# GNN layer on one core: the ReLU as a maximum with zeros in PSUM, and the last tile of every block fetched row by row

## What was changed

The slots whose last tile is fetched by rows are now all eight, where they were six; in the last rounds four, where they were three. SyncE and ScalarE each fetch 64 rows in a block, where they fetched 48; in the last rounds SyncE fetches 64 where it fetched 48. The ReLU of a chunk, a tensor_scalar with the constant 0, becomes a tensor_tensor maximum with a column of zeros in PSUM, broadcast along the row (the first column of the iota, which holds 0).

```diff
-SINGLE = (5, 6, 7, 1, 2, 3)
-SINGLE_LATE = (5, 7, 2)
+SINGLE = (5, 6, 7, 0, 1, 2, 3, 4)
+SINGLE_LATE = (5, 7, 1, 3)
...
                 dve.wait_ge(summed, b * PAIRS + q + 1)
-                dve.tensor_scalar(hidden, hidden, 0.0, None, ALU.max).then_inc(hidden_relued, 1)
+
+                dve.tensor_tensor(hidden, hidden, iota_ps[:, 0:1].to_broadcast([P, tiles_of(b, q) * D]), ALU.max).then_inc(hidden_relued, 1)
```

## The computation

```python
# x (12500,128), src and dst (400000,), dst sorted; edge_attr (400000,64), all float32
h = jnp.maximum(_layernorm(x, axis=-1), 0.0)
m_in = jnp.concatenate([h[src], edge_attr], axis=1)
messages = jax.nn.relu(m_in @ msg_w1 + msg_b1) @ msg_w2 + msg_b2
aggregated = jax.ops.segment_sum(messages, dst, num_segments=12500)
u_in = jnp.concatenate([h, aggregated], axis=1)
out = x + jax.nn.relu(u_in @ upd_w1 + upd_b1) @ upd_w2 + upd_b2
```

## Baseline

| | |
|---|---|
| time, median of 3 (range) | 3881.73 us (3880.79 to 3882.7) |
| profiled execution, its time / its span | 3877.51 us / 3875.8 us |
| GpSimd (POOL) busy | 2917.7 us, 75% |
| TensorE (PE) busy; mean granted clock | 2365.0 us, 61%; 0.741 |
| VectorE (DVE) busy | 1733.2 us, 45% |
| gathers from the table, POOL | 2,959; mean 959 ns, median 944 ns, 940 at the least |
| issue between gathers, POOL | 906.3 us in 2,971 |
| POOL waiting for TensorE's sums | 31.0 us |
| row fetches, SyncE / ScalarE | 5,824 / 5,184 |
| chain that ended last | POOL 46%, issue 23%, PE 13%, DMA 6%, SyncE's queue 5% |
| the addition (L1049), 1,024 elements a partition | 1.22 us |
| the ReLU (L1168), 1,024 elements a partition | 0.71 us |

### Profiler output for the unedited kernel

How to read it: one execution, slowest core, us unless ns; L and a number is a source line. 1 busy time by engine, 2 the same in 40 slices (tenths; PEclk the granted TensorE clock), 3 DMA queues, 4 the chain that set the end, 5 groups by cost and what they waited for, 6 DMA issues and landing times.

```text
span 3875.8 us, 55762 instructions
## 1 busy us (share of the span) xinstructions
PE 2365.0 (61%) x10696; PEld 2042.0 (53%) x10696; DVE 1733.2 (45%) x1991; ACT 138.5 (4%) x258; POOL 2917.7 (75%) x3047
## 2 busy tenths in 40 slices
PE   6576655656566666566556655655566666565665
PEld 4565545555455555555555545545555555555555
DVE  6665534434444434443444444443444444454444
ACT  6310000000000000000000000000000000000000
POOL 7777767777777777777777777777777777777776
PEclk9787777677777777777776777777776677777767
DMA  8333333322322322233232232222223223333322
GB/s 233 91 87 88 95 75 81 85 79 79 87 79 79 87 79 80 81 84 79 79 86 79 79 87 79 79 87 80 79 79 88 79 79 92 97 109 110 113 82 68
DMA packets 174198, 342.86 MB, mean 88 GB/s; under 512 B 83543, under 2 KB 95623, under 8 KB 173515
## 3 DMA queue, kind: packets, MB, share of 16 engines
q0 software_dynamic: 97248, 199.36, 19.9%
q1 hardware_dynamic: 57877, 125.02, 10.3%
q10 hardware_dynamic: 18774, 15.81, 1.6%
HBM read 327.11 MB, written 12.81 MB: 88 GB/s over the span
## 4 chain that ended last, share of the span: by engine, by line
POOL 46%; issue 23%; PE 13%; DMA 6%; SPq 5%; DVE 4%; ACT 1%; ACTq 0%; POOLq 0%; DVEq 0%
POOL x_all L472 23%; POOL rows L472 23%; PE pre L558 7%; PE seg L611 4%; SPq L359 3%; DMA rows<-table,index 3%; DMA x_all<-table,index 2%; DVE rows L1049 1%; DMA attrs<-in_attr 1%; DVE x_all L1049 1%; SPq L355 1%; ACT rows L830 1%; PE spare L656 1%; PE pre L579 0%; DVE space L1089 0%
## 5 line engine op out<-in xcount | busy, mean ns | idle before, releaser
L558 PE MATMUL pre<-w_attr_sb,attrs 128*128 128x256 f32 x3126 | 1284.3, 580 | 1386.5 <-DVE rows L1049 665.3
L472 POOL DMA_INDIRECT x_all<-table,index x1493 | 1431.4, 959 | 455.4 <-issue 447.2
L472 POOL DMA_INDIRECT rows<-table,index x1466 | 1406.3, 959 | 457.8 <-issue 435.0
L558 PEld LDWEIGHTS pre<-w_attr_sb,attrs 128*128 128x128 f32 x3126 | 869.6, 292 | 1608.4 <-DVE rows L1049 675.2
L1049 DVE TENSOR_TENSOR x_all<-pre,x_all 128x1024 f32<-128x1024 f32 x192 | 235.0, 1224 | 944.6 <-DMA x_all<-table,index 763.5
L1049 DVE TENSOR_TENSOR rows<-pre,rows 128x1024 f32<-128x1024 f32 x189 | 231.0, 1222 | 938.3 <-DMA rows<-table,index 813.2
L611 PEld LDWEIGHTS seg<-space,rows 128*128 128x128 f32 x3178 | 464.6, 224 | 26.6 <-DVE rows L1168 4.0
L611 PEld LDWEIGHTS seg<-space,x_all 128*128 128x128 f32 x3072 | 457.2, 227 | 21.2
L611 PE MATMUL seg<-space,rows 128*128 128x80 f32 x3178 | 444.1, 301 | 5.0 <-DVE rows L1168 3.6
L1103 DVE TENSOR_REDUCE h_space<-space 128x240 f32<-128x1920 f32 x130 | 438.4, 3372 | 0.0
L611 PE MATMUL seg<-space,x_all 128*128 128x80 f32 x3072 | 435.4, 304 | 0.0
(11 more groups left out here) (84 smaller groups left out, 557.7 us busy)
## 6 DMA issues: line engine op xcount, KB each, us to landing
attrs<-in_attr SPq DMA_DIRECT2D x130, 768.0 KB
x_all<-table SPq DMA_DIRECT2D x3008, 0.5 KB
rows<-table SPq DMA_DIRECT2D x2816, 0.5 KB
rows<-table ACTq DMA_DIRECT2D x2688, 0.5 KB
x_all<-table ACTq DMA_DIRECT2D x2496, 0.5 KB
x_all<-table,index POOLq DMA_INDIRECT x1493, 2.5
rows<-table,index POOLq DMA_INDIRECT x1466
table<-rows SPq DMA_DIRECT2D x20, 224.0 KB
```

The costliest lines, as they stand in the source:

```text
L472: pool.indirect_dma_start(slot_rows(j)[:, t, :], None, source, bass.IndirectOffsetOnAxis(index[0:EDGES, j, t:t + 1], 0))\
L558: return pe.matmul(columns(j, q, PAIR)[:, two * 2 * D:(two + 1) * 2 * D], attrs[:, j % 2, start:start + EDGES], w_attr_sb[:, :], start=Tru ...
```

## Timing with the edit

The edit cost 3.0% of the run time.

The changed kernel takes 3999.1 us (3996.45 to 4001.41, 8 runs) beside 3882.22 us before (3879.13 to 3884.51, 8 runs): ratio 1.0302, 95% interval 1.0291 to 1.0313. It is slower by 117 us.

A forecast was written before the change was run, and what follows sets the result against it. The prediction took GpSimd's gathers to bound the kernel: 3882 less 82 us (44 for stretching, 38 for thirty gathers) plus a 68 us stall is 3868, and 2 us or more of jitter gives 3870 us, range 3843 to 3900.

The forecast's parts named there:

- Taking away the stretched gathers, 44 us: GpSimd's gathers that meet the old ReLU are stretched; the new ReLU should take away 2,929 x 15 ns = 44 us.
- Thirty gathers less: Two more slots fetched by rows in rounds 1 to 14 and two late ones save 30 x 1.26 = 38 us.
- A stall of some 68 us more ahead of block 16: Blocks 4 to 14 each delay the attributes by 6.2 us on SyncE, so GpSimd stalls some 68 us more.
- That SyncE's longer block, about 28.0 us, fits within the 28.7 us of GpSimd's gathers: Mid-kernel, SyncE's idle time takes 6.2 us more of row fetches, barely: about 28.0 us against 23 gathers x 1.247 = 28.7.
- the idle time that it read as 8.6 us: In the middle of the kernel SyncE stands idle 8.6 us of a block before the next edge attributes.
- The 2 us added to the sum for SyncE's jitter: Jitter of a SyncE without slack was to take 2 us or more on top of 3868.
- The danger named: SyncE's block comes to 29 us, 0.3 us over GpSimd's in 110 blocks: 33 us, 3901 us; chance of slower 0.25.
- those 18.7 us: At 480 us TensorE waits 18.7 us for its attributes, read as SyncE running without a pause behind GpSimd.

## Review

### Why the prediction was wrong

The main cause: every fetch of a single row goes through one and the same DMA engine, which took 4.3 of them per us beside its share of the gathers, and the change raised them from 96 to 128 in a block (24 tiles of 128 edges, worked through in three chunks). At 4.32 per us 128 need 29.6 us, and GpSimd needs only 28.7 for the block's gathers. A queue of some 19 row fetches stood behind SyncE and another behind ScalarE, and that engine's sixteenth of every gather came late: the addition that needs it began 8 to 11 us after the issue of the chunk's last gather, where it had been 1.7 to 2.7 (medians). GpSimd, allowed to be three chunks ahead, waited for the sums: a block took 30.0 us. With ScalarE's row fetches left out, and SyncE's issue kept as it was, the addition began after 1.7 us, a block took 28.5 us, and the kernel 3870.7 us for 3999.1.

- **Taking away the stretched gathers, 44 us: right.** With the new ReLU alone the kernel took 3842.6 us for 3881.1, 38 us less, and the mean gather fell from 959 to 947 ns. The Trainium skill, "SBUF — State Buffer", section "Who interferes with whom", says that tensor_scalar can enter a mode in which VectorE holds the port pair that it shares with GpSimd, and that tensor_tensor has no such mode, though with both inputs in SBUF it gets in the way of GpSimd's reads (here one stands in PSUM). The trace agrees: 238 of the 258 gathers above 960 ns overlapped the old ReLU, and with the new one 7 of 2,959 were that long, none beside the ReLU.
- **Thirty gathers less (two more slots in each of 14 rounds, not one, and two late ones), 38 us: right as a saving of GpSimd's own time** (busy and issue fell from 3744 to 3649 us together with the stretching), but it was not the time that came to bound the block.
- **A stall of some 68 us more ahead of block 16, from which GpSimd may be only three chunks ahead: right in mechanism, somewhat small.** SyncE, with 64 rows to issue in a block, sends the attributes 27.8 us apart where it was 21.4, and GpSimd's lead ends in stalls of 82.7 and 9.6 us, where the longest wait had been 9.0: some 82 us more. With no row queue at all, ScalarE's fetches left out, it was still 72.3 us, so this part is SyncE's time.
- **That SyncE's longer block, about 28.0 us, fits within the 28.7 us of GpSimd's gathers, so that the rows cost nothing more once the start is over: this is the step that failed.** It counted the time in which SyncE issues the fetches, and that was right (25.0 us for 64; the idle time that it read as 8.6 us is 8.3, which changes nothing). It didn't ask what carries them out. The steady part was forecast at GpSimd's own 28.7 us a block and came to 30.0: 1.3 us in the 82 blocks from 881 to 3340 us is 106 us of the 129 between the forecast 3870 and the measured 3999; the stall at the start, 82 us for 68, is another 14. The 2 us added to the sum for SyncE's jitter rest on no row, and no run measured them.
- **The danger named, that SyncE's own block comes to 29 us and bounds the kernel to the end, 3901 us: the wrong resource.** The block was longer because of landings, and SyncE itself stood waiting before half of the attribute loads (up to 5.3 us), for sums that were late themselves.

The parts don't add up: the rows alone cost 130 us (4011.5 us), the ReLU alone gives 38, and together they cost 117, not 92. Beside the full set of rows the new ReLU is worth only 12 us. That the block is then set by landings, which shorter gathers do not hasten, fits this and was not tested by itself.

The trace of the kernel before held the sign. From 300 to 480 us SyncE and ScalarE fetch rows without a pause; from 380 to 470 the rows already went at 4.27 per us with 25 and 26 waiting, and around there a gather landed as late as 14.8 us after its issue, where 2.5 is usual. The chain of waits has an attribute load issued at 479.54 us that took 18.7 us to land. The prediction read those 18.7 us as SyncE being late, but the load had been issued: 120 of its 128 large packets had begun by 484.1 us, and the last 8 only from 493.1 to 497.1. It was one DMA engine that was late. Against 4.3 per us, 128 rows in 28.7 us ask for 4.46.

What stays open: by what rule that engine shares itself among its queues. With all three standing, it began one gather packet for some six row packets, one every 1.3 us, where GpSimd issues a gather every 1.25 us; that alone lets the gathers' share fall behind, but why it is six wasn't tried. Nor was it tried whether 112 rows a block (3.9 per us) would still have gone without a queue, or 128 from SyncE's queue alone.

### What to carry to other kernels

Before moving work from a busy queue to many small DMAs, count the DMAs per us on the engine that serves them, and look in the trace for a stretch where they already run without a pause: its rate is the limit beside that much other traffic, and the landing times in it are the price. Making such a DMA smaller need not help (4 bytes for 512 gave nothing back here), and every large transfer that has a share on that engine lands late with it. Savings on an engine that has slack in a closed loop (gather, land, sum, allow the next gather) need not add to what other parts cost; measure the parts one by one, as here the one that gives 38 us was hidden under the one that costs 130.

### What the runs showed of the hardware

- Single-row DMAs from SyncE and ScalarE together, standing in a queue beside the gathers, went at 4.27 to 4.32 per us; at 3.27 per us they stood in no queue to speak of (2 each). While GpSimd issued no gather, from 490 to 550 us of the changed kernel, they went at 5.28 per us. With 4 bytes in place of 512 the kernel took 3995.5 us for 3999.1.
- The queues on that engine do slow each other: while row fetches stood waiting, the addition began 8 to 11 us after the last gather of its chunk was issued (medians by chunk of the block), and 1.7 to 3.0 us when they did not. Nine gather packets left behind at 476.9 us began one by one until 488.86, 13 us after the last gather was issued.
- A register load on SyncE took 1.16 us for sixteen registers and 0.30 us for four; one of three on VectorE took 0.75 us.
- VectorE's maximum with a broadcast column of PSUM took 1.22 us for 1,024 elements a partition, its tensor_scalar in SBUF 0.71 us, and the slower one made the kernel 38 us faster.
